# A transformer block on one core: bias rows spread by matmuls of ones, a new load order, a new order table and twenty idle matmuls where there were ten

## The chip, the core and the metric

The kernel runs on one core of a Trainium2 chip. A core has a matrix engine (TensorE, PE in the profile), a vector engine (VectorE, DVE), a scalar engine (ScalarE, ACT), a general engine (GpSimd, POOL) and a sync engine (SyncE, SP) that here only issues transfers. The metric is the device time of one execution in microseconds; lower is better. TensorE's clock has two levels, 1.2 and 2.4 GHz, and the profile shows which one was granted.

## The reference

```python
x = x + attn(layernorm(x), Wq, bq, Wk, bk, Wv, bv, Wo, bo)
x = x + ffn(layernorm(x), gate_w, up_w, down_w, gate_scale, up_scale, down_scale)
# x: (1, 1024, 256) f32, 16 heads of 16, rotary q and k, causal softmax
# xq = einsum('bse,fe->bsf', x, Wq) + bq       (the same for k and v)
# ffn: weights rounded to fp8 e4m3 and used in f32; silu(x@gate * gs) * (x@up * us), then @down * ds
```

All tensors are f32. A product of two f32 matrices is made here of a rounded high part (fp32r) and a low remainder each, and three of the four part products are added.

## The kernel before, in words

The 1024 rows are eight tiles of 128 (`T` = 8), in two chunks of four (`TC` = 4). For each tile t: `stats`, `mean`, `eps` on VectorE, `power` (1/sqrt) on GpSimd and `xn` on VectorE normalise it; `turn_xn` transposes it on TensorE; `xn_copy` (ScalarE) and `xn_low` (VectorE) take its high and low part out of PSUM; `qk` and `qk_low` project to q and k, `v` to v; `bias` and `bias_v` (VectorE) add the bias rows. Then come the rotary products (`rope` on GpSimd, `rope_cos` on VectorE or GpSimd), `rope_sum`, the split into parts (`high`, `low`) and four `turn_stack` transposes, whose results ScalarE or VectorE copies into `q_stack` and `k_stack`.

The attention weights are read as they lie in memory, 128 rows to a block, and transposed by `turn_w` (four 128x128 transposes for each of Wq, Wk, Wv, Wo); `w_copy` (ScalarE) writes the high part into `w_t` (`wo_t` for Wo) and `w_low` (VectorE) the low part. The first `qk` needs `w_low` of Wq and of Wk, the first `v` that of Wv.

After that come the scores for the row maxima (`max`, with a causal mask set by `set_mask`; reduced by `taken` on VectorE), the shifts, the scores again, `exp` on ScalarE, `mask` on GpSimd, `pv`, `turn_o` and `norm`, the output projection, the second layer norm, and the feed-forward part (`gate`, `up`, `down`). The gate, up and down weights are rounded beside the attention by VectorE and GpSimd.

The order on every engine is not written out by hand. `plan_steps` (line 265) gives each step an engine, a duration and what it comes after, with the planned landing of every load in a table `arrivals`; `Plan.solve` (line 158) places the steps one by one, choosing among those that can start within a `PATIENCE` of the first by urgency plus a number from the table `FAVOUR` (eight numbers for each kind of step). It also hands out the eight PSUM banks. Each engine then runs its list strictly in order. What the planner expects of durations and landings only sets the order; on the chip every step waits on semaphores.

The loads stand ahead of the lists and in a fixed order. SyncE issues x (tile 0), Wq, x (tile 1), the rotary tables of chunk 0 (cosine and sine), x (tiles 2 and 3), x (tiles 4 to 7), the tables of chunk 1, the causal mask, bo, Wo and the scales. ScalarE issues the identity, Wk, bq, bk, Wv and bv, and then loads its function table. A bias row of 256 numbers is read 128 times, once for each partition, into `bias_bc`.

`WARM_UP` names steps ahead of which TensorE runs idle matmuls: a 128x128 block of zeros (`warm`, a piece of `probs`) times 128x512 zeros in bf16 into PSUM bank 7, whose result nobody reads. Before, these are 8 ahead of the first `turn_w` and 2 ahead of `turn_xn` of tile 1.

## Time and profile before

| what | us |
|---|---|
| three runs: median (lowest to highest) | 233.44 (232.41 to 234.29) |
| the profiled execution: its own time | 231.95 |
| its span, first to last instruction | 230.2 |
| TensorE busy | 206.5 (90%) |
| VectorE busy | 183.7 (80%) |
| ScalarE busy | 133.9 (58%) |
| GpSimd busy | 121.6 (53%) |

The span is the part of the execution that the trace shows; 1.75 us lie around it. An engine's busy time leaves out waits and the issuing of transfers. The mean granted clock of TensorE is 0.973 of full speed. In the rows further below PE is TensorE, PEld its weight loads, "x8" a count of instructions merged into one row, and an idle time in brackets names what ended it.

### The profile page before, as it was taken

Reading aid. Unit: us, or ns where it says so; the run is one execution under the profiler, and the core shown is the slowest. Engines: PE = TensorE matmul, PEld = TensorE weight load, DVE = VectorE, ACT = ScalarE, POOL = GpSimd, SP = SyncE. Lnnn points to the kernel's source line nnn. Section 1 sums busy time; section 2 is a strip of 40 time slices with the busy share of each in tenths; the row PEclk is TensorE's granted clock in tenths of the full one; section 3 lists DMA queues with packets and bytes.
Section 4 is the critical chain, followed back from the end, with each engine's and each line's share of the span. In section 5 each row is a group of like instructions: output and inputs, shape, how many; then the busy total and the mean of one; then the engine's idle time right before and its main releaser. Section 6 shows DMA issues by size and latency. Waiting matters only on the chain.

```text
span 230.2 us, 4308 instructions
## 1 busy us (share of the span) xinstructions
PE 206.5 (90%) x1466; PEld 126.7 (55%) x1466; DVE 183.7 (80%) x324; ACT 133.9 (58%) x213; POOL 121.6 (53%) x147
## 2 busy tenths in 40 slices
PE   7496998799998998999999899999999899999970
PEld 3365777665863453444444344344444488888860
DVE  5489899999999799998888999899475079955712
ACT  2225286365575476476976668596898653564420
POOL 3059057894055368629535812773680414565654
PEclk9889799999999799999999999999999999999997
DMA  5960000000020001101102000101000000001102
GB/s 161 231 133 0 4 0 0 0 4 0 6 73 0 3 6 34 38 3 37 34 3 70 3 23 6 46 0 48 27 3 0 0 3 1 0 3 46 46 4 91
DMA packets 10085, 6.84 MB, mean 30 GB/s; under 512 B 4240, under 2 KB 10000, under 8 KB 10064
## 3 DMA queue, kind: packets, MB, share of 16 engines
q1 hardware_dynamic: 8944, 5.58, 8.5%
q10 hardware_dynamic: 1120, 0.98, 1.9%
q8 instruction: 13, 0.21, 0.4%
q14 instruction: 8, 0.07, 0.1%
HBM read 5.38 MB, written 1.05 MB: 28 GB/s over the span
## 4 chain that ended last, share of the span: by engine, by line
PE 59%; DVE 19%; issue 5%; POOL 5%; ACT 4%; DMA 4%; POOLq 1%; SPq 0%; DVEq 0%; ACTq 0%
PE ps L1232 11%; DVE maxes L1004 10%; PE ps L1272 9%; PE ps L1215 7%; PE ps L1195 7%; PE ps L1169 4%; PE ps L1283 3%; PE ps L1147 3%; ACT probs L848 3%; PE ps L1254 3%; DMA x_sb<-in_L_attn_x_dram 3%; PE ps L1179 2%; PE ps L1159 2%; DMA w_work<-in_L_ffn_up_w_dram 2%; PE ps L1203 1%
## 5 line engine op out<-in xcount | busy, mean ns | idle before, releaser
L848 ACT ACTIVATE probs<-ps 128x1024 f32<-128x1024 f32 (+3 forms) x96 | 74.9, 815 | 28.2 <-PE ps L1215 27.3
L1004 DVE TENSOR_REDUCE maxes<-ps 128x2 f32<-128x1024 f32 (+2 forms) x80 | 85.5, 1108 | 5.1 <-PE ps L1195 4.8
L1232 PE MATMUL ps<-probs,v_ones 128*32 128x512 f32 (+3 forms) x384 | 41.1, 506 | 0.3 <-POOL probs L785 0.2
L1215 PE MATMUL ps<-q_stack,k_stack 50*128 50x512 f32 (+3 forms) x192 | 36.9, 402 | 2.9 <-DVE maxes L1004 1.6
L1195 PE MATMUL ps<-k_stack,q_stack 48*128 48x512 f32 (+3 forms) x192 | 35.8, 400 | 1.6 <-DVE maxes L1004 1.1
L785 POOL TENSOR_SCALAR_AFFINE_SELECT probs<-probs 128x512 f32<-128x512 f32 x32 | 20.8, 655 | 26.3 <-ACT probs L848 26.3
L1215 PEld LDWEIGHTS ps<-q_stack,k_stack 50*128 50x128 f32 x192 | 18.7, 185 | 28.3 <-ACT probs L848 17.4
L1195 PEld LDWEIGHTS ps<-k_stack,q_stack 48*128 48x128 f32 x192 | 17.3, 187 | 16.8 <-issue 5.9
L793 POOL TENSOR_TENSOR fl<-fuse,fh 128x512 fp32r<-128x512 f32 x12 | 15.4, 1289 | 14.1 <-ACT fh L885 14.1
L1169 PE MATMUL ps<-ident_sb,parts 128*128 128x128 f32 x128 | 20.2, 287 | 1.4 <-DVE v_ones L946 1.1
L757 POOL TENSOR_TENSOR qk_sin<-w_work,sin_sb 128x256 f32<-128x256 f32 x16 | 17.0, 1085 | 6.7 <-DVE w_work L940 6.7
L768 POOL TENSOR_TENSOR w_work<-w_work 128x384 f32<-128x384 f32 (+1 forms) x14 | 12.5, 891 | 15.2 <-DVE w_work L985 15.2
L1169 PEld LDWEIGHTS ps<-ident_sb,parts 128*128 128x128 f32 x128 | 14.8, 145 | 4.6 <-DVE v_ones L946 1.3
L1179 PE MATMUL ps<-mask_bf,ident_bf 128*128 128x128 bf16 (+1 forms) x96 | 15.1, 239 | 1.5 <-DVE maxes L1004 0.8
L839 ACT CAST k_stack<-ps 128x512 fp32r<-128x512 f32 x16 | 9.3, 587 | 8.9 <-PE ps L1169 8.9
L879 ACT ACTIVATE tanh_sb<-ps,half_gate 128x512 f32<-128x512 f32 x12 | 8.3, 690 | 10.6 <-PE ps L1272 10.1
L1232 PEld LDWEIGHTS ps<-probs,v_ones 128*32 128x32 f32 x384 | 8.0, 108 | 11.0 <-issue 7.7
L1147 PE MATMUL ps<-w_t,xn_t 128*128 128x512 f32 x32 | 10.7, 463 | 3.5 <-DVE w_t L921 2.9
L1283 PE MATMUL ps<-w_down,fh 128*128 128x256 f32 x48 | 12.2, 288 | 1.0 <-POOL fl L793 1.0
L770 POOL TENSOR_TENSOR w_work<-w_work 128x384 f32<-128x384 f32 (+1 forms) x14 | 12.5, 892 | 1.1
L736 POOL TENSOR_TENSOR rstd<-var_eps,minus_half 128x1 f32<-128x1 f32 x8 | 5.2, 652 | 14.4 <-DVE var_eps L912 14.4
L835 ACT CAST parts<-qk_rot 128x512 fp32r<-128x512 f32 x16 | 9.1, 618 | 5.3 <-DVE qk_rot L965 5.3
(99 smaller groups left out, 367.4 us busy)
## 6 DMA issues: line engine op xcount, KB each, us to landing
out_dram<-out_sb SPq DMA_DIRECT2D x4, 256.0 KB, 2.1
...
w_work<-in_L_ffn_down_w_dram SPq DMA_DIRECT2D x6, 128.0 KB, 2.0
...
x_sb<-in_L_attn_x_dram SPq DMA_DIRECT2D x2, 128.0 KB, 4.1
w_in<-in_L_attn_Wq_dram SPq DMA_DIRECT2D x1, 256.0 KB, 3.6
w_in<-in_L_attn_Wk_dram ACTq DMA_DIRECT2D x1, 256.0 KB, 3.8
```

The lines of the kernel that those rows point to most:

```text
L757: last = nc.gpsimd.tensor_tensor(o[:, :, :, a], v[:, :, :, 1 - a], s[:, :, a].unsqueeze(1).to_broadcast([P, 2 * H, D // 2]), ALU.mult)
L785: nc.gpsimd.affine_select(out=block_, in_=block_, compare_op=ALU.is_ge, fill=0.0, base=0, pattern=[[0, G], [1, P]], channel_multiplier=-1) ...
L848: nc.scalar.activation(probs[:, k % PROBS, 2 * pair:2 * pair + 2, q0:C], ps[:, b0:b1 + 1:b1 - b0, q0:C], ACT.Exp, scale=SCALE).then_inc(ex ...
L1004: nc.vector.reduce_max(maxes[:, u % 2, k0 // C, col:col + 2 * ni].rearrange("p (i b) -> p b i", b=2), ps[:, bank:bank + 2, 0:ni * w].rearr ...
L1147: nc.tensor.matmul(ps[:, bank[0], :], xn_t[:, n % 4, 0, k, :], w_t[:, part, k, 0:2 * E], start=(part == 0 and k == 0), stop=False, skip_gr ...
L1169: last = nc.tensor.transpose(ps[:, bank[0], h * P:(h + 1) * P], parts[:, t % 2, b // 2, 2 * i:2 * i + 2, :].rearrange("p h r -> p (h r)"). ...
L1179: nc.tensor.matmul(ps[:, o, 0:ni * w].rearrange("p (i w) -> p i w", i=ni)[:, :, w - P:w], ident_bf[:, :], mask_bf[:, 0:ni, :], start=True, ...
L1195: last = nc.tensor.matmul(ps[:, bank[a], i * w:(i + 1) * w], half(q_stack, g, h, STACK)[:, t * P:(t + 1) * P], half(k_stack, g, h, STACK)[ ...
L1215: last = nc.tensor.matmul(ps[:, bank[i], q0:C], half(k_stack, g, h, ROWS)[:, j * P:(j + 1) * P], half(q_stack, g, h, ROWS)[:, c * C + q0:( ...
L1232: last = nc.tensor.matmul(ps[32 * h:32 * h + 32, o, q0:C], v_ones[:, j, (g * G + h) * (D + 1):(g * G + h) * (D + 1) + 32], probs[:, k % PR ...
L1272: last = nc.tensor.matmul(ps[:, bank[0], :], w[:, k, it * P:(it + 1) * P], xs[:, k, :], start=(k == 0 and a == 0), stop=(k == EK - 1 and a ...
L1283: last = nc.tensor.matmul(ps[:, o[i // 2], (i % 2) * E:(i % 2 + 1) * E], fs[:, n % 2, i * P:(i + 1) * P], w_down[:, it, :], start=(it == 0 ...
```

## The change

- The three bias rows are loaded once each, one after the other, into one partition of `probs` (`bias_row`), right behind the identity on ScalarE's queue. VectorE first sets a row of ones in the same partition. Two matmuls of a new kind of step, `spread`, multiply the column of ones by the bias row (bq and bk in 512 columns, bv in 256; plain f32), and ScalarE copies the two results into `bias_bc` (`bias_copy`).
- The attention weights are read two rows to a partition, so that one piece of a load is 2 KB and not 1 KB long. The transposed blocks then hold every second output column, and `w_copy` and `w_low` write them with a step of two.
- Wv moves from ScalarE's queue to SyncE's, behind x (tiles 2 and 3); Wo moves ahead of bo. The rotary tables of chunk 0 move from SyncE's queue to ScalarE's, behind its function table; those of chunk 1 move behind the causal mask.
- The table of planned landings, `PATIENCE` and all of `FAVOUR` are new, and so is the order of the steps on every engine.
- Idle matmuls: 4 ahead of the first `spread`, 6 ahead of `qk` 0, 3 ahead of `turn_xn` 1, 2 ahead of `qk` 1, 2 ahead of `qk` 2 and 3 ahead of `turn_stack` 0. That is 20 instead of 10. They are the same product as before, zeros by zeros; the identity is not among their operands.

```diff
 FAVOUR = {
-    'turn_w': (-5000, -5000, -300, -5000, 0, 0, 0, 10000),
+    'turn_w': (-1000, -5000, 5000, -1000, 1000, -3000, 5000, -3000),
...
-WARM_UP = {("turn_w", 0): 8, ("turn_xn", 1): 2}
+WARM_UP = {("spread", 0): 4, ("qk", 0): 6, ("turn_xn", 1): 3, ("qk", 1): 2, ("qk", 2): 2, ("turn_stack", 0): 3}
...
-    arrivals = {"x_in": [3250, 5600, 8200, 8200, 10400, 10400, 10400, 10400], "w_in": [4900, 5600, 9000, 13000],
-                "bias_in": [7200, 9500], "rope_in": [8000, 11500], "bo_in": [12500], "mask_in": [12000]}
+    arrivals = {"x_in": [3250, 5400, 6400, 6400, 8800, 8800, 8800, 8800], "w_in": [4400, 5000, 7200, 13000],
+                "bias_in": [3500], "rope_in": [9200, 13000], "bo_in": [14500], "mask_in": [10000]}
...
+    for i, (ns, copy_ns) in enumerate(((1300.0, 480.0), (440.0, 260.0))):
+        p.add(("spread", i), "tensor", ns, [("bias_in", 0)], banks=1)
+        p.add(("bias_copy", i), "scalar", copy_ns, [("spread", i)], frees=("spread", i))
...
-                sp.dma_start(w_in[:, n, :, :], (Wq, Wk, Wv, Wo)[n].rearrange("(b p) e -> p b e", p=P)
+                sp.dma_start(w_in[:, n, :, :], (Wq, Wk, Wv, Wo)[n].rearrange("(p b) e -> p b e", p=P)
...
             load_x(0)
             load_w(0)
             load_x(1)
-            load_rope(0)
             load_x(2)
+            load_w(2)
             load_x(3)
-            load_rope(1)
...
-            act.dma_start(w_in[:, 1, :, :], Wk.rearrange("(b p) e -> p b e", p=P)).then_inc(qkv_w_in[1], 16)
-            act.dma_start(bias_bc[:, 0:E], bq.rearrange("(a n) -> a n", a=1).to_broadcast([P, E])).then_inc(qk_bias_in, 16)
...
+            for i, b in enumerate((bq, bk, bv)):
+                act.dma_start(bias_row[:, i * E:(i + 1) * E], b.rearrange("(a n) -> a n", a=1)).then_inc(bias_in, 16)
+            act.dma_start(w_in[:, 1, :, :], Wk.rearrange("(p b) e -> p b e", p=P)).then_inc(qkv_w_in[1], 16)
             act.wait_ge(warm_set, 1)
             nc.scalar.activation(exp_of_zero[:, :], warm[0:1, 0:1], ACT.Exp)
+            for table, sb_table in ((cos_t, cos_sb), (sin_t, sin_sb)):
+                load_rope(act, table, sb_table, 0)
...
+                elif kind == "spread":
+                    pe.wait_ge(ones_set, 1)
+                    pe.wait_ge(bias_in, 48)
+                    o, w = BIAS_PARTS[n]
+                    nc.tensor.matmul(ps[:, bank[0], 0:w], ones_row[:, :], bias_row[:, o:o + w],
+                                     start=True, stop=True).then_inc(bias_spread, 1)
```

The first steps on TensorE, before. A name left of the arrow is what is written, right of it what is read: `probs` 128x512 is an idle matmul, `w_in` a transpose of weights, `w_work` the transpose of a normalised tile, `w_t,xn_t` 128x512 is `qk` (x4) or `qk_low` (x2), and 128x256 is `v`.

```order
L1120 MATMUL ps<-probs 128x512 x8
L1132 MATMUL ps<-ident_sb,w_in 128x128 x4
L1139 MATMUL ps<-ident_sb,w_work 128x128 x2
L1132 MATMUL ps<-ident_sb,w_in 128x128 x4
L1147 MATMUL ps<-w_t,xn_t 128x512 x4
L1120 MATMUL ps<-probs 128x512 x2
L1139 MATMUL ps<-ident_sb,w_work 128x128 x2
L1152 MATMUL ps<-w_t,xn_t 128x512 x2
L1132 MATMUL ps<-ident_sb,w_in 128x128 x4
L1147 MATMUL ps<-w_t,xn_t 128x512 x4
```

The same place now; L1153 is `spread`.

```order
L1135 MATMUL ps<-probs 128x512 x4
L1153 MATMUL ps<-probs 128x512
L1147 MATMUL ps<-ident_sb,w_in 128x128 x4
L1160 MATMUL ps<-ident_sb,w_work 128x128 x2
L1147 MATMUL ps<-ident_sb,w_in 128x128 x4
L1153 MATMUL ps<-probs 128x256
L1147 MATMUL ps<-ident_sb,w_in 128x128 x4
L1135 MATMUL ps<-probs 128x512 x6
L1168 MATMUL ps<-w_t,xn_t 128x512 x4
L1135 MATMUL ps<-probs 128x512 x3
L1160 MATMUL ps<-ident_sb,w_work 128x128 x2
L1135 MATMUL ps<-probs 128x512 x2
```

Both `spread` steps, the transposes of Wv and six idle matmuls now stand ahead of the first `qk`, and five idle matmuls stand between it and the second, where there were two.

On VectorE, the last rows ahead of the first `bias` (`w_work<-ps,bias_bc`), before; `xn_t` is `xn_low`, `w_work<-x_sb` is `xn`, `w_t` is `w_low`.

```order
L921 TENSOR_TENSOR w_t<-ps,w_t 128x2x256
L926 TENSOR_TENSOR xn_t<-ps,xn_t 128x256
L917 TENSOR_SCALAR w_work<-x_sb,mean_var,rstd 128x256
L904 BN_STATS stats<-x_sb 128x6
L909 BN_AGGR mean_var<-stats 128x2
L904 BN_STATS stats<-x_sb 128x6
L912 TENSOR_SCALAR var_eps<-mean_var 128x1
L909 BN_AGGR mean_var<-stats 128x2
L912 TENSOR_SCALAR var_eps<-mean_var 128x1
L926 TENSOR_TENSOR xn_t<-ps,xn_t 128x256
L940 TENSOR_TENSOR w_work<-ps,bias_bc 128x512
```

And now, from the third `w_low` on:

```order
L937 TENSOR_TENSOR w_t<-ps,w_t 128x2x2x128
L928 TENSOR_SCALAR var_eps<-mean_var 128x1
L933 TENSOR_SCALAR w_work<-x_sb,mean_var,rstd 128x256
L920 BN_STATS stats<-x_sb 128x6
L933 TENSOR_SCALAR w_work<-x_sb,mean_var,rstd 128x256
L925 BN_AGGR mean_var<-stats 128x2
L941 TENSOR_TENSOR xn_t<-ps,xn_t 128x256
L928 TENSOR_SCALAR var_eps<-mean_var 128x1
L941 TENSOR_TENSOR xn_t<-ps,xn_t 128x256
L920 BN_STATS stats<-x_sb 128x6
L941 TENSOR_TENSOR xn_t<-ps,xn_t 128x256
L955 TENSOR_TENSOR w_work<-ps,bias_bc 128x512
```

Ahead of the first `bias` VectorE now has two more `stats`, one more `mean`, one more `eps`, two more `xn`, one more `w_low` and one more `xn_low` than before. Further on, all `turn_stack` steps of tile 0 come behind `qk` of tile 4 on TensorE, where before they came behind `qk` of tile 2.

## Rows read from the trace of the kernel before

**Rows 1.** The page: each engine's busy time, share of the span, instructions.

```profile
PE 206.5 (90%) x1466; PEld 126.7 (55%) x1466; DVE 183.7 (80%) x324; ACT 133.9 (58%) x213; POOL 121.6 (53%) x147
```

**Rows 2.** Windows: from:to length, busy of each engine, granted clock, DMA share, GB/s.

```profile
0.00:14.60 14.60, 10.30 (x36) 6.12 (x37) 7.76 (x21) 3.98 (x8) 3.38 (x12) 0.88 0.80 204
14.60:28.00 13.40, 10.69 (x60) 8.36 (x59) 12.16 (x24) 5.06 (x10) 8.73 (x9) 0.87 0.08 5
28.00:160.00 132.00, 123.49 (x951) 67.75 (x949) 123.48 (x189) 86.28 (x132) 75.07 (x88) 0.99 0.07 19
160.00:230.20 70.20, 62.02 (x426) 44.46 (x422) 40.32 (x93) 38.58 (x64) 34.38 (x38) 0.98 0.05 18
```

**Rows 3.** Waits of VectorE, 0 to 28 us: total, times, longest.

```profile
DVE stats L904 <- DMA x_sb<-in_L_attn_x_dram: 4.6, 2, 2.4
DVE w_work L940 <- PE ps L1152: 0.8, 1, 0.8
```

**Rows 4.** The chain of waits at the start: start, length, what.

```profile
1.70 5.90 DMA x_sb<-in_L_attn_x_dram
...
9.65 2.04 PE ps L1147 x4
...
13.86 0.94 PE ps L1147 x4
...
23.44 2.05 PE ps L1169 x8
```

**Rows 5.** Timeline to 29 us: start, length, engine, line, what, count.

```profile
1.38 3.60 PE L1120 MATMUL ps<-probs 128*128 128x512 bf16 x8 [1.38 <-POOL probs L726]
...
2.26 0.45 ACTq L807 DMA_DIRECT2D bias_bc<-in_L_attn_bk_dram  x1
...
4.97 1.09 PE L1132 MATMUL ps<-ident_sb,w_in 128*128 128x128 f32 x4
...
6.10 0.59 ACT L821 CAST w_t<-ps 128x512 fp32r<-128x512 f32 x1 [0.58 <-PE ps L1132]
6.13 0.60 PE L1132 MATMUL ps<-ident_sb,w_in 128*128 128x128 f32 x4
...
8.19 0.66 DVE L921 TENSOR_TENSOR w_t<-ps,w_t 128x512 fp32r<-128x512 f32 x1
...
12.29 0.43 DVE L904 BATCH_NORM_STATS2 stats<-x_sb 128x6 f32<-128x256 f32 x1 [2.13 <-DMA x_sb<-in_L_attn_x_dram]
...
13.91 0.68 DVE L940 TENSOR_TENSOR w_work<-ps,bias_bc 128x512 f32<-128x512 f32 x1
...
14.51 0.41 DVE L917 TENSOR_SCALAR w_work<-x_sb,mean_var,rstd 128x256 f32<-128x256 f32 x1
...
28.36 1.28 PE L1169 MATMUL ps<-ident_sb,parts 128*128 128x128 f32 x8
```

**Rows 6.** Loads in the first 25 us: KB each, us from issue to landing.

```profile
x_sb<-in_L_attn_x_dram SPq DMA_DIRECT2D x2, 128.0 KB, 4.1
w_in<-in_L_attn_Wq_dram SPq DMA_DIRECT2D x1, 256.0 KB, 3.6
ident_sb<-in_ident_dram ACTq DMA_DIRECT2D x1, 64.0 KB, 2.6
```

**Rows 7.** Windows of half a microsecond, columns as in rows 2.

```profile
7.00:7.50 0.50, 0.00 (x0) 0.00 (x0) 0.00 (x0) 0.45 (x1) 0.00 (x0) 1.00 1.02 178
...
10.00:10.50 0.50, 0.50 (x2) 0.40 (x2) 0.15 (x1) 0.00 (x0) 0.00 (x0) 0.50 1.09 359
...
24.00:24.50 0.50, 0.50 (x4) 0.28 (x3) 0.50 (x2) 0.00 (x0) 0.00 (x0) 0.50 0.00 0
```

**Rows 8.** The chain later on: one `pv` step, f32, 512 columns.

```profile
159.11 1.00 PE ps L1232 x8
```

**Rows 9.** A window later on, columns as in rows 2.

```profile
70.00:80.00 10.00, 8.90 (x56) 3.73 (x53) 8.29 (x11) 4.69 (x7) 5.36 (x8) 0.83 0.00 2
```

**Rows 10.** VectorE's largest wait, 28 to 160 us: total, times, longest.

```profile
DVE maxes L1004 <- PE ps L1195: 4.8, 9, 1.6
```

194 lines of the change are left out of this document (101 added, 93 removed), and 14 rows, old and new, of the table FAVOUR.

## The prediction, on record before the changed kernel ran

> **What bounds the kernel now.** I read the page first, then windows of the whole span, then the waits of VectorE and the chain in the first 28 us, and last the timeline there, because that is where most of the change lies. The page says that TensorE is busy for 206.5 of 230.2 us and VectorE for 183.7 [rows 1]. The windows say that this is not one regime [rows 2]. From 28 to 160 us both stand at 123.5 of 132.0 us: they feed each other, and VectorE's largest wait there is 4.8 us for score matmuls [rows 10]. From 160 us on it is TensorE (62.0 of 70.2, with a tail in which it has nothing left), while VectorE has 40.3. Only the start is loose: by 28 us VectorE has worked 7.76 + 12.16 = 19.92 us, so it has stood idle for 8.1. Of these 4.6 us are two waits for tiles of x, and 0.8 us a wait for `qk_low` [rows 3]. Whatever VectorE gains in the start moves the stretch in which it is nearly always busy, and with it what follows.
>
> The first of those waits is the chain itself: tile 1 is issued at 1.70 and lands 5.90 us later [rows 4]. VectorE runs its list in order, so the `w_low` of Wq, whose input ScalarE had written by 6.10 + 0.59 = 6.69, starts only at 8.19, behind the statistics of tile 1 [rows 5]. The first `qk` then starts at 9.65 and takes 2.04 us where the second takes 0.94 in the same chain [rows 4]: in between the granted clock fell to 0.50 [rows 7].
>
> **The change part by part.**
>
> *Loads.* Three bias loads of 128 KB, 384 KB in all, become 3 KB, and the rotary tables leave SyncE's queue ahead of the tiles. The channel is full until 14.6 us (share 0.80, 204 GB/s) [rows 2]; 381 KB at that rate are 1.9 us of channel. For tile 1 the row is the other load of its size: the two have a median of 4.1 us and one took 5.90, so the other took 2.3 [rows 4, 6]. Wq, issued just ahead of tile 1 in both kernels, takes 3.6 for twice the bytes. I take 3.8 for tile 1, from the nearer of the two rows, Wq's: it lands at 5.5 and not at 7.6. The bounds are 2.3 (landing at 4.0) and 5.9 (nothing gained). Tiles 2 and 3 had the other half of the 4.6 us; they are needed only after two `w_low` now, near 8.5, and I take this wait as gone. That is 2.1 + 2.2 = 4.3 us of VectorE's idle time.
>
> *The spread.* It takes part of that back, because it stands ahead of the first weight transpose and TensorE runs in order. The last of the three bias rows is the fourth load on ScalarE's queue, whose fourth issue stands at 2.26 [rows 5]; at the identity's 2.6 us to land [rows 6] it is there at 4.8. Its own price has no row. The lower bound is an fp32r matmul of the same 512 columns, 0.94 / 4 = 0.24 us [rows 4]. The nearest row is `pv`, plain f32 like `spread`. The trace has 384 records for its 48 steps of four matmuls, two for each matmul, so eight records in 1.00 us are one step [rows 8]; its four matmuls write different partitions and run side by side, so one of 512 columns takes about 1.0. At half the clock it is 2.0, the upper bound. I take 1.8, near the upper bound, because eight idle matmuls at this place took 3.60 us, 0.45 each [rows 5], twice the 0.24 that 512 columns take later. So `spread` ends at 6.6, and the first `turn_w` starts at 6.6 instead of 4.97. The Trainium skill ("FP8 and Floating Point Precision", section TensorE Precision Notes) says that true FP32 takes four passes through the array. By that rule this matmul is four times the 0.45 of an idle one, 1.8 us, and the sum stays as it is.
>
> From there: transposes 0.6, a bias copy and a `w_copy` of 0.6 each on ScalarE [rows 5], and `w_low` of Wq from about 8.0, of Wk from about 8.9 to 9.5. VectorE has the statistics of tiles 1 and 2 in between and idles about 2 us. The two `w_low` so end where they ended before (9.5). The second `spread` and the six transposes and idle matmuls that follow lie on TensorE: the transposes of Wv wait for a bank that the first `w_low` frees, end at 9.5, and six idle matmuls at full clock (0.22 each) hold the first `qk` until 10.8. It then runs at full clock and ends at 11.8, as before (11.69).
>
> *The first bias.* Behind it stand three idle matmuls, tile 1's transposes, two idle ones, the second `qk`, transposes, a mask and `qk_low` 0: 0.65 + 0.3 + 0.45 + 0.95 + 0.3 + 0.2 + 0.45 = 3.3 us, by the 0.94 of four matmuls [rows 4], half of the 0.60 of four transposes [rows 5], and 0.2 as an estimate for the mask. The first `bias` starts at 15.2, against 13.91 [rows 5]: 1.3 us later. But VectorE has by then done more of its list, by its timeline: two `stats` (0.43), two `xn` and an `xn_low` of the same size (0.41), one `w_low` (0.66) [rows 5], and one `mean` and one `eps`, which I estimate at 0.3 together since they touch a few elements: 0.86 + 1.23 + 0.66 + 0.3 = 3.1 us in all. Net gain at this point: 3.1 - 1.3 = 1.8 us. GpSimd's rotary chain starts 1.3 us later; its cover is its own slack, 3.38 + 8.73 = 12.1 of 28 us busy [rows 2]; without it, 1.3 us would be the cost.
>
> *The second cold stretch.* At 23.44 eight transposes of the stacks take 2.05 us where they take 1.28 at 28.36; the clock stands at 0.50 [rows 4, 5, 7]. It fell in TensorE's gaps just ahead of them. Now `qk` 3 and 4 and three idle matmuls stand there. TensorE gains 0.8 us on these eight and as much on what follows at the low clock, and VectorE the idle time that this caused, its 0.8 us wait for `qk_low` and 0.2 more [rows 3]. I take 1.0.
>
> *What costs nothing.* Ten more idle matmuls at 0.22 are 2.2 us; apart from the ones priced above they lie in the 28.0 - 10.30 - 10.69 = 7.0 us in which TensorE is idle in the start [rows 2]. Two bias copies on ScalarE (9.0 of 28 us busy) are hidden except the one counted. The memset of the row of ones is 128 numbers. Weights written with a step of two: bounded by nothing and by one duration more, 3 x 0.66 us on VectorE; I take nothing, since the element count is the same.
>
> *The new order behind 28 us.* No row prices it. VectorE idles there for 8.5 us, TensorE as much [rows 2]; a new order can give back a part or add as much. I take nothing, and 1.5 us either way for the range.
>
> Sum: 1.8 + 1.0 = 2.8 us. The profiled execution took 231.95 us, so 229.15 for one like it. It lies 1.49 below the median of the runs shown; against that median the forecast is 233.44 - 2.8 = **230.6 us**.
>
> **The rivals.**
>
> *The clock stays low before the first qk (slower).* Only four idle matmuls open the kernel, and they end near 3.1 us; then TensorE waits for the bias rows. If the granted clock is at half when the six idle matmuls start, they take 6 x 0.45 = 2.7 us and not 1.3, the transposes and the second `spread` 1.0 more, the `qk` 2.04, the five idle ones 2.2 and not 1.1, the second `qk` 1.9: 1.4 + 1.0 + 1.1 + 1.1 + 1.0 = 5.6 us more for the first bias. That turns the gain of 2.8 into a loss of 2.8: 236.2. It decides from a granted clock of 0.50 at 9.5 us. For it: the clock was at 0.50 at 10.0 after TensorE had stood still from 6.7 to 9.65 [rows 7]. Against it: in the same rows it still reads 1.00 at 7.0, and the new gaps are shorter. The Trainium skill ("TensorE: Matmul & The Clock Gate", section PE-mode transpose) says that transposes do not count as busy for the clock gate; by it this rival is likelier, since between 6.6 and 9.5 there is little else. The trace does not bear it out so far: the transposes at 4.97 took 1.09 us and those at 6.13 only 0.60 [rows 5]; the clock rose while they ran, though behind eight idle matmuls. Chance 0.13.
>
> *The gain is absorbed.* From 28 us on TensorE is as busy as VectorE, and if the new order lets them wait 2 us more for each other, or the last stretch starts with more left for TensorE, the start is worth nothing: 232.5 to 234. For it: equal busy shares in rows 2. Chance 0.22.
>
> *More than the start.* Between 70 and 80 us the clock is at 0.83 and VectorE idles 1.7 us [rows 9]. If the new order avoids that and half of the 4.8 us that VectorE waits for scores, the time is 230.6 - 1.7 - 2.4 = 226.5. Nothing in the rows says which way the order falls. Chance 0.15.
>
> **How the numbers follow.** The forecast has 0.50; its own range takes in the bounds. Tile 1 at 4.0 adds nothing, because `w_low` waits for the late transposes anyway; at 7.6 it takes 0.5 away. `spread` at 0.24 adds 1.5, at 2.0 it takes 0.2 away. The order behind 28 us has 1.5 either way. Taken as independent (root of the squares) that is 2.1 us more gain or 1.6 less: 228.5 to 232.2. About 1% (2.3 us) is what a measurement of this kernel tells from no change, so the border lies at 231.1. Faster by over 1%: 0.8 of the forecast's 0.50 and all of 0.15, 0.55. Within 1%: the rest of the forecast and the absorbed gain, 0.32. Slower: 0.13. The range of 226.5 to 234.5 leaves out the slower rival and a part of the case beyond the start.
>
> **What would show it.** Right: tile 1 lands by 5.8; the first weight transpose starts between 6.0 and 7.0; `spread` takes 1.5 to 2.0 us; the first `qk` starts at about 10.8, takes about 1.0 us and the granted clock stands at 1.00 from there to 28 us; VectorE idles 5 to 5.5 us in the first 28 and not 8.1. Wrong: a clock of 0.50 in the first `qk`, a first `bias` later than 17 us, or VectorE idling over 10 us between 28 and 160.

## The result

The changed kernel is slower. Its four runs took 237.42 to 247.44 us, median 242.6; beside them the kernel before took 233.84. The ratio to before is 1.024, with an interval of 1.015 to 1.034; it leaves out the runs that a low clock made longer (here two of four, 244.89 and 247.44 us), which is why it is smaller than the ratio of the medians. The forecast was 230.6, range 226.5 to 234.5.

The profiled execution took 240.31 us against 231.95, and its span is 8.1 us longer. The page's line of busy times (compare [rows 1]):

```profile
span 238.3 us, 4340 instructions
...
PE 213.6 (90%) x1479; PEld 130.0 (55%) x1480; DVE 187.0 (78%) x325; ACT 134.6 (56%) x215; POOL 121.9 (51%) x147
```

The same windows as in [rows 2], same columns:

```profile
0.00:14.60 14.60, 12.09 (x31) 6.18 (x32) 7.92 (x21) 4.75 (x9) 4.03 (x13) 1.00 0.76 180
14.60:28.00 13.40, 13.21 (x71) 9.43 (x71) 10.74 (x22) 3.72 (x9) 8.19 (x8) 1.00 0.00 1
28.00:160.00 132.00, 119.41 (x912) 68.32 (x910) 124.36 (x188) 81.89 (x128) 72.83 (x86) 0.97 0.06 18
160.00:238.30 78.30, 68.94 (x470) 46.06 (x470) 43.99 (x96) 44.23 (x70) 36.90 (x42) 0.97 0.06 18
```

TensorE's busy time includes what a lower clock or half pace stretches. Behind 28 us TensorE is busy for 188.35 us (119.41 + 68.94), where before it was 185.51 (123.49 + 62.02 [rows 2]), and idle for 21.95 us, where before it was 16.69. The 8.1 us of the span are these two differences, 2.8 and 5.3.

By 28 us VectorE has worked 18.66 us, 1.3 less than before, though all its waits for x are gone. Its waits there now (answering to [rows 3]):

```profile
DVE w_work L933 <- PE ps L1160: 3.2, 1, 3.2
DVE w_t L937 <- ACT w_t L834: 3.0, 3, 2.2
```

Both are waits for TensorE, the second through ScalarE's copy. Its timeline (start, length; answering to [rows 5]) shows why:

```profile
1.38 1.89 PE L1135 MATMUL ps<-probs 128*128 128x512 bf16 x4 [1.38 <-POOL probs L739]
...
4.40 2.04 PE L1153 MATMUL ps<-probs 1*128 1x512 f32 x2 [1.13 <-DMA probs<-in_L_attn_bv_dram]
...
6.38 1.11 PE L1147 MATMUL ps<-ident_sb,w_in 128*128 128x128 f32 x4
...
7.79 1.11 PE L1147 MATMUL ps<-ident_sb,w_in 128*128 128x128 f32 x4
...
8.83 1.22 PE L1153 MATMUL ps<-probs 1*128 1x256 f32 x2
...
9.98 1.11 PE L1147 MATMUL ps<-ident_sb,w_in 128*128 128x128 f32 x4
...
10.89 2.77 PE L1135 MATMUL ps<-probs 128*128 128x512 bf16 x6
...
13.10 2.27 PE L1168 MATMUL ps<-w_t,xn_t 128*128 128x512 f32 x4
...
16.87 1.16 PE L1168 MATMUL ps<-w_t,xn_t 128*128 128x512 f32 x4
```

Four transposes take 1.11 us where they take 0.60 at full pace [rows 5], six idle matmuls 2.77, and the first `qk` 2.27 where the second takes 1.16. Read from these equal groups, TensorE works at half pace from 4.40 to about 15 us, and everything there stands in one chain. The first `bias` starts at 19.02, not 13.91:

```profile
19.02 0.69 DVE L955 TENSOR_TENSOR w_work<-ps,bias_bc 128x512 f32<-128x512 f32 x1
```

### The profile page after: what moved, and what is told of

It reads as the page before. It is cut to its first block, busy times and chain, and to the rows that moved or that the text cites. A ratio compares the mean times of both kernels' runs of the same rounds, so it can differ in the third digit from the quotient of the medians.

```text
span 238.3 us, 4340 instructions
## 1 busy us (share of the span) xinstructions
PE 213.6 (90%) x1479; PEld 130.0 (55%) x1480; DVE 187.0 (78%) x325; ACT 134.6 (56%) x215; POOL 121.9 (51%) x147
## 4 chain that ended last, share of the span: by engine, by line
PE 51%; DVE 26%; issue 10%; POOL 5%; ACT 3%; DMA 2%; POOLq 1%; ACTq 1%; DVEq 0%
DVE maxes L1019 14%; PE ps L1293 8%; PE ps L1253 7%; PE ps L1236 6%; PE ps L1216 6%; PE ps L1190 4%; PE ps L1304 3%; PE ps L1168 2%; PE ps L1275 2%; ACT probs L863 2%; PE ps L1200 2%; PE ps L1135 2%; POOL fl L806 2%; DVE w_work L994 1%; PE ps L1224 1%
## 5 line engine op out<-in xcount | busy, mean ns | idle before, releaser
L1236 PE MATMUL ps<-q_stack,k_stack 50*128 50x512 f32 (+3 forms) x192 | 36.0, 395 | 5.5 <-DVE maxes L1019 4.8
L1216 PE MATMUL ps<-k_stack,q_stack 48*128 48x512 f32 (+3 forms) x192 | 36.4, 407 | 1.1 <-ACT probs L863 0.8
L1216 PEld LDWEIGHTS ps<-k_stack,q_stack 48*128 48x128 f32 x192 | 17.7, 188 | 15.2 <-ACT probs L863 7.3
L1081 DVE SCALAR_TENSOR_TENSOR gated<-tanh_sb,ps 128x512 f32<-128x512 f32 x12 | 8.2, 686 | 13.8 <-ACT tanh_sb L894 13.8
L770 POOL TENSOR_TENSOR qk_sin<-w_work,sin_sb 128x256 f32<-128x256 f32 x16 | 17.4, 1111 | 1.9 <-DVE w_work L955 1.9
L1200 PE MATMUL ps<-mask_bf,ident_bf 128*128 128x128 bf16 (+1 forms) x96 | 15.6, 245 | 1.5 <-DVE maxes L1019 0.5
L894 ACT ACTIVATE tanh_sb<-ps,half_gate 128x512 f32<-128x512 f32 x12 | 8.3, 691 | 11.5 <-PE ps L1293 11.5
L1091 DVE SCALAR_TENSOR_TENSOR fuse<-gated,half_gu,ps 128x512 f32<-128x512 f32 x12 | 8.9, 744 | 6.1 <-PE ps L1293 3.9
L854 ACT CAST q_stack<-ps 128x512 fp32r<-128x512 f32 x13 | 7.5, 586 | 9.2 <-PE ps L1190 9.2
L1200 PEld LDWEIGHTS ps<-mask_bf,ident_bf 128*128 128x128 bf16 x96 | 7.0, 99 | 10.0 <-issue 3.5
```

Of the source, the lines that this page charges most:

```text
L770: last = nc.gpsimd.tensor_tensor(o[:, :, :, a], v[:, :, :, 1 - a], s[:, :, a].unsqueeze(1).to_broadcast([P, 2 * H, D // 2]), ALU.mult)
L1200: nc.tensor.matmul(ps[:, o, 0:ni * w].rearrange("p (i w) -> p i w", i=ni)[:, :, w - P:w], ident_bf[:, :], mask_bf[:, 0:ni, :], start=True, ...
L1216: last = nc.tensor.matmul(ps[:, bank[a], i * w:(i + 1) * w], half(q_stack, g, h, STACK)[:, t * P:(t + 1) * P], half(k_stack, g, h, STACK)[ ...
L1236: last = nc.tensor.matmul(ps[:, bank[i], q0:C], half(k_stack, g, h, ROWS)[:, j * P:(j + 1) * P], half(q_stack, g, h, ROWS)[:, c * C + q0:( ...
```

## The theories

*Start.* The chain on TensorE (four idle matmuls, a wait for the bias rows, the spread, transposes, the second spread, six idle matmuls, `qk`) delays the first `bias` by 5.1 us at half pace, and a kernel whose VectorE is nearly always busy from there on passes that on. *Order.* The new order behind the start costs by itself: it makes TensorE wait longer, whatever the start. *Loads.* Wk and Wv, now issued later, are the cause. A first `bias` at the same time does not mean the same work done, since the new order puts 3.1 us more of VectorE's work ahead of it; so it is used below as a landmark within one order, and between orders with that caution.

## Experiments

In each, the time is the median (lowest to highest) and the ratio that to the kernel before on the same chip, where the record has one; "span" is that of the profiled execution alone. Executions of one kernel differ, the changed kernel's spans from 235.6 to 244.7, so the difference of two spans counts only beside the ratios or with rows that repeat from kernel to kernel.

### More idle matmuls at the head, and Wk earlier

```diff
-WARM_UP = {("spread", 0): 4, ...
+WARM_UP = {("spread", 0): 8, ...
```

> The changed kernel with 8 idle matmuls ahead of the first spread and not 4, all else as changed. Theory C (the cold start: with 4 the clock never rises before the first qk ends, and the late first bias carries the loss): the slow pace ends near 6 us as before, the six idle matmuls take about 1.3 us and not 2.8, the first qk about 1.0 and not 2.3, the first bias starts near 15.5 and not at 19.0, and the time falls by 3 to 4 us against the changed kernel, to about 236.5. Theory O (the new order table behind the start carries the loss): the start gets faster in the same way, but the time falls by under 1 us. Theory R (one-row matmuls and transposes keep the clock down whatever stands ahead): no change of pace before 15 us, 240.

244.1 us (239.9 to 247.7). The spread fell to 1.12 us and the first transposes to 0.66, but then TensorE waited 1.16 us for Wk, and the pace was at half again from there:

```profile
4.91 1.12 PE L1153 MATMUL ps<-probs 1*128 1x512 f32 x2
5.96 0.66 PE L1147 MATMUL ps<-ident_sb,w_in 128*128 128x128 f32 x4
...
7.99 0.84 PE L1147 MATMUL ps<-ident_sb,w_in 128*128 128x128 f32 x4 [1.16 <-DMA w_in<-in_L_attn_Wk_dram]
8.76 1.22 PE L1153 MATMUL ps<-probs 1*128 1x256 f32 x2
9.91 1.12 PE L1147 MATMUL ps<-ident_sb,w_in 128*128 128x128 f32 x4
10.81 2.77 PE L1135 MATMUL ps<-probs 128*128 128x512 bf16 x6
13.02 2.27 PE L1168 MATMUL ps<-w_t,xn_t 128*128 128x512 f32 x4
```

The first `bias` came at 18.90. Eight idle matmuls at the head are not enough, and these runs were no faster than the changed kernel's. The same with Wk issued ahead of the bias rows:

```diff
+            act.dma_start(w_in[:, 1, :, :], Wk...).then_inc(qkv_w_in[1], 16)
             for i, b in enumerate((bq, bk, bv)):
...
-            act.dma_start(w_in[:, 1, :, :], Wk...).then_inc(qkv_w_in[1], 16)
```

> The changed kernel with 8 idle matmuls ahead of the first spread and Wk issued ahead of the three bias rows on ScalarE's queue. With 8 idle matmuls alone the pace rose at 5.9 us and fell again while TensorE waited 1.16 us for Wk (landed 7.9). Theory C1 (the late Wk breaks the warm start): Wk lands near 6, the pace stays full through the second spread and the six idle matmuls (1.3 us), the first bias comes near 15, and the time is 236 to 238. Theory C2 (transposes and one-row matmuls do not keep the clock up, whatever the gap): the second spread, the transposes of Wv and the six idle matmuls are at the low pace again, first bias near 18, 240 or more.

244.1 us (241.2 to 246.1). The wait for Wk went, one of 1.68 us for the bias rows came, and the first `bias` stood at 18.98. The spread still took 1.09 us, but the transposes behind it 0.90, 1.06 and 1.12 with no wait between them, and the six idle matmuls 2.77. Late Wk is not the cause by itself.

### The six idle matmuls left out; both spreads later

```diff
-WARM_UP = {("spread", 0): 4, ("qk", 0): 6, ...
+WARM_UP = {("spread", 0): 4, ...
```

> The changed kernel without the six idle matmuls ahead of the first qk. Theory I (they are on the chain and cost their 2.8 us): the first qk starts 2 to 2.6 us earlier, still at the low pace (2.3 us), and the pace rises later in the list; net 0 to 2 us less. Theory W (they are what lifts the clock for all that follows): the second qk and what follows are at the low pace as well, the first bias is not earlier, and the time is the same or up to 2 us more.

237.4 us (237.0 to 245.4), ratio 1.020 (1.014 to 1.027), span 235.8. The `qk` started at 11.06, still took 2.06, and the first `bias` came at 16.89, 2.1 us sooner; the span fell by 2.5. In this place the six idle matmuls delay the first `bias`: they stand in the chain and do not restore the pace. What that is worth in time is less sure: the three runs compared took 237.0 to 237.6 us, the changed kernel's two 237.4 and 240.3.

Both spreads behind `turn_xn` 1 (with their copies):

```diff
+        pe_list.remove(("spread", i))
...
+    at_xn = pe_list.index(("turn_xn", 1))
+    pe_list[at_xn + 1:at_xn + 1] = [("spread", 0), ("spread", 1)]
```

> The changed kernel with both spreads moved from ahead of the first weight transpose to behind turn_xn 1 (their ScalarE copies with them), everything else in the changed order, the four idle matmuls ahead of the first weight transpose. Theory S (the spreads at the low pace, 3.2 us on TensorE's chain, are the cost): the first weight transpose starts near 4.5 and not at 6.4, the first qk near 10 and not at 13.1, the first bias near 16 and not at 19, and the time falls by about 3 us to 236 or 237. Rival L (the loads of Wk and Wv set the pace then): the first qk gains under 1.5 us and the time 1 us or less.

243.3 us (237.7 to 247.1), ratio 1.030 (1.017 to 1.043), span 236.0. The first `qk` started at 11.42 and took 2.21; the spreads took 1.55 at 14.45 and held up the first `qk_low`, so the first `bias` came at 18.47. Moving the spreads alone behind the slow stretch brings the first `bias` forward by 0.5 us.

### Idle matmuls between the short steps

```diff
+WARM_UP = {("spread", 0): 8, ("turn_w", 0): 3, ("turn_w", 1): 3, ("spread", 1): 2, ("turn_w", 2): 2,
+           ("turn_xn", 1): 3, ("qk", 1): 2, ("qk", 2): 2, ("turn_stack", 0): 3}
```

> The changed kernel with its idle matmuls laid between the short steps of the start: 8 ahead of the first spread, 3 ahead of turn_w of Wq, 3 ahead of turn_w of Wk (inside the wait for Wk), 2 ahead of the second spread, 2 ahead of turn_w of Wv, none ahead of the first qk; everything else as it is. If transposes and one-row products do not keep TensorE at full pace but idle matmuls do, the second spread takes about 0.6 us and not 1.2, turn_w of Wk and Wv 0.6 and not 1.1, and the four matmuls of the first qk 0.9 to 1.2 us and not 2.3; the first bias comes near 17.0 and the time is 2 us below that with 8 idle matmuls alone (242). If it was the wait for Wk that lets the pace fall whatever fills it, the qk takes 2.3 us again and nothing is gained.

239.8 us (236.1 to 242.8), ratio 1.021 (1.010 to 1.032), span 234.3. The pace is whole everywhere:

```profile
8.77 0.69 PE L1154 MATMUL ps<-probs 1*128 1x256 f32 x2
...
9.84 0.60 PE L1148 MATMUL ps<-ident_sb,w_in 128*128 128x128 f32 x4
10.19 1.17 PE L1169 MATMUL ps<-w_t,xn_t 128*128 128x512 f32 x4
```

The first `bias` came at 14.98, 4 us sooner than in the changed kernel, with 28 idle matmuls in all and not 20. So the delay of the first `bias` came from the half pace and from the six idle matmuls that ran at it.

This is also the start that the prediction wrote down for the changed kernel: first `qk` at 10.19 (10.8 forecast), first `bias` at 14.98 (15.2), a granted clock of 1.00 until 28 us, and VectorE idle for 28.00 - 22.80 = 5.2 us there (5 to 5.5 forecast). Yet the kernel is 2.1% slower than before. Its windows:

```profile
0.00:28.00 28.00, 26.27 (x139) 17.57 (x141) 22.80 (x54) 11.02 (x22) 15.77 (x25) 1.00 0.39 95
28.00:160.00 132.00, 119.40 (x909) 66.40 (x908) 124.45 (x183) 81.97 (x127) 70.72 (x83) 0.97 0.07 19
160.00:234.30 74.30, 65.08 (x442) 44.35 (x441) 39.99 (x90) 41.57 (x67) 35.49 (x39) 0.97 0.05 17
```

Behind 28 us TensorE is busy for 184.48 us, 3.9 less than in the changed kernel and 1.0 less than before: the start is repaired. But it is idle for 21.82 us there, just as in the changed kernel (21.95), and 5.1 more than before (16.69). The span fell by 4.0 us against the changed kernel's profiled execution; the runs compared fell only from 237.4 and 240.3 us to 236.1 and 238.7. What is left is the order's, as shown further below.

### The kernel before, started late

34 and then 48 idle matmuls ahead of its first `qk`:

```diff
-WARM_UP = {("turn_w", 0): 8, ("turn_xn", 1): 2}
+WARM_UP = {("turn_w", 0): 8, ("qk", 0): 34, ("turn_xn", 1): 2}
```

> The kernel before, with 34 idle matmuls ahead of its first qk, which moves the first bias from 13.9 to about 19 us, where the changed kernel has it, and nothing else. Theory C (the late first bias carries the loss, whatever the order): the time rises by 4 to 5 us to 238. Theory A (a late start is absorbed behind, as VectorE has slack): it rises by under 2 us. What lies between this and the changed kernel belongs to the order behind the start.

> The kernel before, with 48 idle matmuls more ahead of the first qk, so that its first bias stands where that of the changed kernel stands, at about 19 us (with 34 it stood at 16.3 against 13.9, and the time was 3.2 us longer). It splits the loss into start and order. If the start explains the whole loss (the late start is passed on one to one and the order behind it is worth nothing), this kernel takes what the changed one takes: 238 to 240 us, and the landmarks (last taken, last exp) are 5 us later than before. If the order behind the start has its own share, this kernel stays 2 to 4 us below the changed one's best runs only by the difference of the first bias, and its runs do not scatter from 237 to 247 as those of the changed kernel do: expected then is 237 to 239 with a scatter under 3 us.

With 34: 236.2 us (234.3 to 238.2), ratio 1.013 (1.005 to 1.021), first `bias` 16.3, not at 19 as meant, span 234.3. With 48: 238.6 (237.5 to 241.0), ratio 1.030 (1.021 to 1.039), span 235.8:

```profile
19.05 0.68 DVE L940 TENSOR_TENSOR w_work<-ps,bias_bc 128x512 f32<-128x512 f32 x1
```

The first `bias` is 5.1 us late, the span 5.6: in the old order a late start is passed on in full. This does not price the changed kernel's start, though both have the same first `bias`: by 28 us VectorE has worked 15.94 us in this kernel and 18.66 in the changed one, which has 3.1 us more of its list ahead of the first `bias`. Behind 28 us TensorE is busy for 190.42 us here and for 188.35 there, but idle for 17.38 here and for 21.95 there. The two kernels are about equally slow for different reasons.

### Single parts of the change on the kernel before

The new places of the idle matmuls alone:

```diff
-WARM_UP = {("turn_w", 0): 8, ("turn_xn", 1): 2}
+WARM_UP = {("turn_w", 0): 4, ("qk", 0): 6, ("turn_xn", 1): 3, ("qk", 1): 2, ("qk", 2): 2, ("turn_stack", 0): 3}
```

> The kernel before with the idle matmuls in the new places: 4 ahead of the first weight transpose and not 8, then 6, 3, 2, 2 and 3 at qk 0, turn_xn 1, qk 1, qk 2 and turn_stack 0. Theory C: the first 10 us are at the low pace, six idle matmuls take 2.7 us behind the early transposes, the first qk about 2.2; but here they start at about 7.5, so the first bias is about 1 to 2 us later than before, and the time is 234 to 237. Theory O: within 1 us of before.

233.4 us (231.9 to 239.0), ratio 1.002 (0.998 to 1.007). Here the six fall into TensorE's wait ahead of the first `qk`. They take 2.09 us and not 2.77, and the `qk` then takes 1.16 us and not 2.04; the first `bias` stands at 14.14. Neutral.

The new loads alone (order and idle matmuls untouched, bias rows still read 128 times):

```diff
-                ... .rearrange("(b p) e -> p b e", p=P)
+                ... .rearrange("(p b) e -> p b e", p=P)
...
             load_x(1)
-            load_rope(0)
             load_x(2)
+            load_w(2)
```

> The kernel before with the new load order and the two-row weight loads, its own order, its own idle matmuls and the bias rows still read 128 times. Both theories: tile 1 of x lands by 5 and not at 7.6, both waits of VectorE for x (4.6 us) go, and the gain is 1 to 3 us, 231 to 232.5. If nothing is gained, the waits were hidden.

234.6 us (232.1 to 244.5), ratio 1.012 (1.004 to 1.020). In the profiled execution, a run of 244.47 us with a mean clock of 0.913, the wait for tiles 2 and 3 is gone, but the one for tile 1 is not:

```profile
DVE stats L907 <- DMA x_sb<-in_L_attn_x_dram: 2.4, 1, 2.4
```

Its statistics start at 7.57, the first transposes at 6.07, after Wq, and the first `bias` at 14.27. In this execution, with the bias rows still read 128 times, the new load order does not bring tile 1 forward.

The ones-matmuls (products of ones by a bias row) alone, in TensorE's gap ahead of the first `qk`, bias rows behind Wk:

```diff
+    at_w = pe_list.index(("turn_w", 1))
+    pe_list[at_w + 1:at_w + 1] = [("spread", 0), ("spread", 1)]
+    at_copy = act_list.index(("w_copy", 1))
+    act_list[at_copy + 1:at_copy + 1] = [("bias_copy", 0), ("bias_copy", 1)]
```

> The kernel before with the ones-matmuls alone: the bias rows are loaded once each behind Wk, the two spreads stand in TensorE's order behind turn_w of Wk, where TensorE waited 2 us for the first qk, and their copies behind that of Wk on ScalarE. Loads, order and idle matmuls as before. If the spread costs only where it stands ahead of work (as at the head of the changed kernel), the two take 1.5 to 1.8 us in that gap, the first qk starts within 0.3 us of before and the time is 232 to 234 us, no change. If it costs the clock too (one-row products let the pace fall), the first qk takes 2 us and not 1, the first bias is 1 us later and the time 234 to 235. If the 384 KB of the repeated reads had held up other loads, the kernel is faster by up to 1 us.

**229.2 us** (228.9 to 229.6), ratio 0.986 (0.981 to 0.991), faster than both kernels. The gain is larger than any of the three cases expected. VectorE's waits for x and TensorE's start:

```profile
DVE stats L921 <- DMA x_sb<-in_L_attn_x_dram: 1.1, 2, 0.6
```

```profile
7.21 1.55 PE L1155 MATMUL ps<-probs 1*128 1x512 f32 x4
8.78 1.16 PE L1170 MATMUL ps<-w_t,xn_t 128*128 128x512 f32 x4
```

The wait of 4.6 us [rows 3] is 1.1 with the loads in their old order: the bias reads had held x up. How much of the 1.4% comes from that, and how much from the filled gap, was not separated. The spreads fill the gap in which the pace used to fall, the first `qk` takes 1.16, and the first `bias` starts at 11.51, 2.4 us sooner; the span is 2.3 shorter, 227.9.

### The same spread at the head

First spread ahead of all, behind four idle matmuls, bias rows ahead of Wk; otherwise the 229.2 us kernel:

```diff
+    pe_list[0:0] = [("spread", 0)]
+    act_list[0:0] = [("bias_copy", 0)]
...
+WARM_UP = {("spread", 0): 4, ("turn_xn", 1): 2}
```

> The kernel before with the spread of bq and bk at the head of TensorE's order, behind 4 idle matmuls and not 8, and the bias rows ahead of Wk, as in the changed kernel; the second spread stays behind turn_w of Wk. Order of all else and loads as before. It prices the place of the spread. If TensorE's pace is the cause (four idle matmuls, then one-row products and transposes at half pace), the spread takes 2.0 us, turn_w 1.1, the first qk 1.7 to 2.3 us and not 1.2, and the first bias comes at 14 to 15.5 and not 11.5: 232 to 234 us. If the place makes no difference, 229 to 230.

234.8 us (232.4 to 239.8), ratio 1.006 (1.001 to 1.012), span 234.2. The spread takes what it took in the changed kernel, and so does the rest of the chain:

```profile
5.20 2.04 PE L1157 MATMUL ps<-probs 1*128 1x512 f32 x2 [1.93 <-DMA probs<-in_L_attn_bv_dram]
7.17 1.11 PE L1151 MATMUL ps<-ident_sb,w_in 128*128 128x128 f32 x4
...
11.05 2.05 PE L1172 MATMUL ps<-w_t,xn_t 128*128 128x512 f32 x4 [0.34 <-DVE w_t L940]
```

First `bias` 15.37 and not 11.51. The place of one step, with four idle matmuls less ahead of it and the bias rows loaded ahead of Wk, turns a gain of 1.4% into a loss of 0.6%.

### Loads, idle matmuls and the stretch to 28 us, on the 229.2 us kernel

The new loads, by the same diff as above:

> The kernel before with the spreads in the gap and, on top, the changed loads: two rows to a partition, Wv on SyncE's queue behind x (tiles 2 and 3), the rotary tables of chunk 0 on ScalarE's, the rest in the new order; order of the steps and idle matmuls as before. With the repeated bias reads gone, VectorE waits only 1.1 us for x. If the gain forecast for the loads came in truth from those 384 KB alone, the new load order is worth nothing more: 229 to 230 us. If Wq and Wk with 2 KB pieces land earlier, the first qk starts up to 0.5 us sooner: 228.5. If Wv now lands behind x and holds turn_w of Wv up (in the changed kernel Wv was issued late), 230 to 232.

232.5 us (227.7 to 236.1), ratio 0.983 (0.971 to 0.994), which rests on two runs. In the profiled one Wq came late (transposes at 6.03), the pace stayed at half and the first `bias` came at 15.52; the lowest, 227.71, is the lowest time of this study. Whether the new loads are better on average is not settled.

Ten idle matmuls at the head:

```diff
-WARM_UP = {("turn_w", 0): 8, ("turn_xn", 1): 2}
+WARM_UP = {("turn_w", 0): 10, ("turn_xn", 1): 2}
```

> The kernel before with the spreads in the gap, and 10 idle matmuls ahead of turn_w of Wq and not 8. With 8 the two turn_w took 1.09 and 1.05 us and the spreads 1.55, all at half pace, and the first qk followed at once (8.78). Two more idle matmuls delay turn_w of Wq by 0.5 to 0.9 us; if they bring TensorE to full pace, the steps take 0.6, 0.6 and 1.1, which gives 1.3 us back: first qk at 8.4 to 8.8, time 228.5 to 229.2. If the steps stay at half pace the kernel is 0.5 to 0.9 us slower: 229.8.

231.0 us (228.0 to 231.8), ratio 0.987 (0.979 to 0.995). (The expectation misreads one row: 1.55 us is what both spreads take at full pace, as here with 1.52; at half pace, in the kernel with the new loads above, they took 2.92.) The start did better than hoped: transposes 0.63 and 0.60, first `qk` at 7.95, first `bias` at 10.57. The time did not follow: between 60 and 110 us the granted clock was 0.90 and not 0.97, and the span is 229.3.

Three idle matmuls ahead of the first `turn_stack`:

```diff
+WARM_UP = {("turn_w", 0): 8, ("turn_xn", 1): 2, ("turn_stack", 0): 3}
```

> The kernel before with the spreads in the gap (229.2 us) and the 3 idle matmuls ahead of the first turn_stack, the only idle matmuls of the change that stand inside the second stretch at a low clock (14 to 28 us, mean granted clock 0.88). The forecast credited them, with those ahead of qk 1 and 2, with 1.0 us. If they lift the clock there, the mean clock of 14 to 28 us is 0.95 or more and the time is 228.3 to 228.9. If VectorE and GpSimd set the pace there, the clock rises and the time stays at 229.2 within 0.3.

230.6 us (228.3 to 233.8), ratio 0.984 (0.978 to 0.991). The stretch to 28 us is at full clock, VectorE works 13.67 us in it and not 12.70, and the span is 227.9 as without them. Windows of this kernel (columns as in rows 2):

```profile
14.00:28.00 14.00, 12.13 (x81) 9.52 (x81) 13.67 (x26) 7.13 (x14) 9.19 (x10) 1.00 0.01 2
60.00:110.00 50.00, 45.97 (x360) 22.78 (x358) 45.03 (x64) 30.51 (x48) 29.68 (x38) 0.93 0.07 22
```

Without them the first window has a clock of 0.88 and the second 0.97. What was won by 28 us was given back by 110: VectorE had worked 99.8 us by then, and 100.0 without them.

### The order

The old `FAVOUR` and `PATIENCE` on the changed kernel's loads and planned landings:

```diff
-    'turn_w': (-1000, -5000, 5000, -1000, 1000, -3000, 5000, -3000),
+    'turn_w': (-5000, -5000, -300, -5000, 0, 0, 0, 10000),
...
```

> The changed kernel with the order tables of before (FAVOUR and PATIENCE), all else as changed, the planned landings and the idle matmuls too. Theory O: close to before, 233 to 235. Theory C: still cold in the start, first bias near 18, total 237 to 240. Its order is a mix (the planner sees the new landings), so a worse number alone would not speak against O.

253.7 us (252.4 to 254.0), ratio 1.092 (1.086 to 1.097). From 28 to 160 us VectorE works 111.85 us (124.36 in the changed kernel), with 16.7 us of waits for score matmuls. Behind 28 us TensorE is idle for 28.9 us. The planner sees the new landings, so this is a third order and tells nothing on the old one, only that a table and the landings it was made for belong together.

The new order without the spreads (bias rows read 128 times again, behind Wk):

```diff
+    for i in range(2):
+        order["tensor"].remove(("spread", i))
+        order["scalar"].remove(("bias_copy", i))
...
+WARM_UP = {("turn_w", 0): 8, ("turn_xn", 1): 3, ("qk", 1): 2, ("qk", 2): 2, ("turn_stack", 0): 3}
```

> The changed kernel without the ones-matmuls: the bias rows are read 128 times each as before, behind Wk on ScalarE's queue, the two spreads and their copies are dropped out of the order with nothing else moved, 8 idle matmuls stand ahead of turn_w of Wq and none ahead of the first qk. The start is then that of before in the changed order. Expected: turn_w of Wq at 5.4, first qk between 9.5 and 11, first bias at 15 to 16. If the start is the whole loss, the time is 233 to 235 us, within 1% of before. If the order behind it costs 2 to 3 us by itself, it is 236 to 238 although the first bias is only 1.5 us later than before.

244.4 us (239.7 to 247.1). The order has the transposes of Wv ahead of the first `qk`, and Wv landed late: TensorE waited 4.88 us for it, and the first `bias` stood at 18.3. Not the clean start that was meant.

The new order on the 229.2 us kernel, nothing else changed: `FAVOUR`, `PATIENCE` and `arrivals` of the change, the spreads put back into the gap.

> The kernel before with the spreads in TensorE's gap (229.2 us) and, on top, the order of the changed kernel; loads, idle matmuls and the place of the spreads are those of the 229.2 us kernel. It prices the order by itself. In three runs so far the changed order stood 2.5 to 3 us above what its first bias explains, with TensorE waiting 8.3 us between 60 and 160 us against 4.7 before (pv for the row maxima 4.3, for neg_max 2.3). If that is the order's own price, the span is that of the 229.2 us kernel, plus the delay of the first bias (the changed order has turn_w of Wv ahead of the first qk, so 1 to 3 us), plus 2.5 to 3: 233 to 236 us. If those waits only moved slack about and the loss came from the late weights, it is 229 to 232.

241.8 us (241.8 to 243.7), ratio 1.039 (1.031 to 1.046), above the expected range. All four runs had a mean clock below 0.95 (0.933 to 0.944), so the ratio is not the order's price alone. Wv again held the first `qk` (10.78, at 2.04), first `bias` 18.54. (The expectation misnames a step: the waits of 4.3 us are those of the second scores, for PSUM banks that the row maxima free, and not of `pv`.)

The same with Wv's three steps moved behind the first `qk`, and 10 idle matmuls:

```diff
+    for steps, step, behind in ((pe_list, ("turn_w", 2), ("turn_xn", 1)), (act_list, ("w_copy", 2), ("xn_copy", 1)),
+                                (order["vector"], ("w_low", 2), ("xn_low", 0))):
+        steps.remove(step)
+        steps.insert(steps.index(behind) + 1, step)
```

> The kernel of the last order run (loads of before, spreads in the gap, changed order, 241.8 us) with two differences: turn_w of Wv, its copy and its w_low stand behind turn_xn 1, xn_copy 1 and xn_low 0, and not ahead of the first qk, and 10 idle matmuls stand ahead of turn_w of Wq. The first qk should then start at 8 to 9 us at full pace, as in the kernel with 10 idle matmuls (7.95; 231.0 us). If the changed order is bad only at its head (it made the first qk wait for Wv), the time is 230 to 232. If its part behind 60 us costs 2.5 us or more by itself, it is 233.5 to 236 us with TensorE waiting about 8 us between 60 and 160 us.

241.2 us (236.6 to 245.5). It missed too: VectorE's list has the statistics of tile 2 ahead of `w_low` of Wk, and waited for that tile, so the first `qk` started at 10.84 and the first `bias` at 19.97. The head of the new order fits only the landings it was made for.

What the order costs behind the start can be read from TensorE's idle time behind 28 us (the length of the windows less its busy time in them). It does not follow the clock: the new loads alone have 16.1 at a mean clock of 0.913 and before has 16.7 at 0.973.

| kernel | order | first `bias` | TensorE idle behind 28 us | span | ratio |
|---|---|---|---|---|---|
| spread in the gap | old | 11.5 | 16.7 | 227.9 | 0.986 |
| before | old | 13.9 | 16.7 | 230.2 | 1 |
| 34 idle ahead of `qk` 0 | old | 16.3 | 16.7 | 234.3 | 1.013 |
| 48 idle ahead of `qk` 0 | old | 19.1 | 17.4 | 235.8 | 1.030 |
| idle between the steps | new | 15.0 | 21.8 | 234.3 | 1.021 |
| without the six | new | 16.9 | 21.5 | 235.8 | 1.020 |
| spreads later | new | 18.5 | 21.6 | 236.0 | 1.030 |
| changed kernel | new | 19.0 | 22.0 | 238.3 | 1.024 |

The other kernels in the old order have 16.1 (new loads alone), 16.3 (new loads on the 229.2 us kernel; spread at the head), 16.4 (ten idle matmuls at the head), 16.6 (new idle matmuls alone) and 16.8 (three ahead of the first `turn_stack`). The two new-order kernels with eight idle matmuls at the head have 22.0 and 21.9, those on the loads of before 19.4 to 21.2. So in the old order neither the loads nor the spreads nor the idle matmuls lengthen this time, and in the new order it is long with a first `bias` at 15.0 as with one at 19.0. The order exchanged alone, on the 229.2 us kernel, brings 2.7 us (19.4 for 16.7); with its own landings it is 5.3 us in the changed kernel. By this count the order has 5.3 us of the 8.1 and the start 2.8. The timed ratios alone, with intervals of about 1% either way, would leave the division open, and all three other parts together in the old order were not run.

The longer waits of TensorE show up in these rows, from 60 to 160 us, changed kernel, and then the 48-idle kernel (old order):

```profile
PE ps L1236 <- DVE maxes L1019: 4.3, 10, 1.0
PE ps L1224 <- DVE neg_max L1033: 2.3, 2, 1.9
```

```profile
PE ps L1215 <- DVE maxes L1004: 1.6, 5, 0.5
PE ps L1195 <- DVE maxes L1004: 0.9, 2, 0.7
```

All such waits sum to 8.3 us against 4.9, and to the same 8.3 in the kernel with idle matmuls between the steps. And VectorE's own work is 187.0 us against 183.1, or 184.6 in the 229.2 us kernel, which has the same steps; `qk_rot` (the rotary sum) takes 7.2 us for 5.8, and the group that makes `neg_max`, which TensorE waits for, takes twice as long (changed kernel, then the 48-idle kernel):

```profile
L1032 DVE TENSOR_SCALAR neg_max<-max_all 128x16 fp32r<-128x16 f32 x4 | 2.4, 611 | 0.1
```

```profile
L1017 DVE TENSOR_SCALAR neg_max<-max_all 128x16 fp32r<-128x16 f32 x4 | 1.2, 294 | 0.1
```

Why these short operations take longer where the new order puts them was not tried. A low clock also came more often with the new order: of 37 runs in the new order (the kernel with the old table left out) 20 had a mean granted clock below 0.95, of 108 in the old order 13. The changed kernel's run of 247.44 us is one of them (0.923); that of 244.89 us had 0.953.

## Why the prediction was wrong

The forecast of 230.6 us was 12.0 below the median of 242.6; between the two profiled executions there is a loss of 8.4 us where a gain of 2.8 was forecast. Two of its steps failed, and with the first one mended the kernel was still slow. By its own steps:

- *Loads: 4.3 us of VectorE's idle time.* The waits went, and tile 1's statistics started at 5.21 (forecast 5.5). They came mostly from the repeated bias reads: with those alone gone they fall from 4.6 to 1.1 us, and with the load order alone changed VectorE still waited 2.4 us for tile 1. The step held, but by 28 us nothing of it was left: waits for TensorE took its place.
- *The spread.* 2.04 us from 4.40 (forecast 1.8 from 4.8), first `turn_w` at 6.38 (forecast 6.6). This step held in its size, but the 2.04 us are half pace, and the next step took that to end with the spread. At full pace the same product takes 1.12 us.
- *"Six idle matmuls at full clock (0.22 each) hold the first `qk` until 10.8. It then runs at full clock."* **This step failed.** The second spread took 1.22 us, the transposes of Wv 1.11, the six idle matmuls 2.77 and not 1.3, the `qk` 2.27 and not 1.0. It started at 13.10 and its matmuls ended at 15.4 and not 11.8. That is the whole of the missing 3.8 us at the first `bias` (19.0 for 15.2) but 0.2 (the forecast's own terms, 11.8 + 3.3, give 15.1). The text had it as a rival with its mechanism (half pace from the spread on, six idle matmuls of 0.45), priced at 236.2, and gave it 0.13, because transposes at 4.97 and 6.13 had sped up in the trace. They stood behind eight idle matmuls; in the changed kernel there were four, and a wait of 1.13 us behind them.
- *Net gain of 1.8 at the first bias.* By 28 us VectorE had done 1.3 us less than before and not 1.8 more, and TensorE had 2.8 us more left. With the pace repaired VectorE had done 2.9 us more (22.80 for 19.93), as the forecast wanted, and TensorE had 1.0 us less left.
- *The second cold stretch: 1.0 us.* It went from the profile (clock 1.00 to 28 us), but where it was removed by itself, on the 229.2 us kernel, nothing was gained: the span stayed at 227.9.
- *The new order behind 28 us: nothing, and 1.5 us either way.* **This step failed too.** Behind 28 us TensorE was idle for 22.0 us and not 16.7: 5.3 us, more than three times the bound. The kernel with idle matmuls between the short steps shows what it means: it has the start that was forecast and is still 2.1% slower than before (interval 1.0 to 3.2), where the forecast was 1.2% faster. Why the order lengthens the waits is open beyond the rows above.
- *The rivals.* The slow one came true in its mechanism, half pace until the first `qk` has ended, and gave the right direction, but its 236.2 counts the start alone: 5.6 us for the first `bias` against a gain of 2.8. Measured are 3.8 us past the forecast 15.2. Its sign did not come: the granted clock read 1.00 in the first `qk`, and it was the other sign, a first `bias` later than 17 us, that told. The absorbed gain (chance 0.22, 232.5 to 234) came true in its mechanism as well: the engines wait longer for each other, and the last stretch starts with more left for TensorE, 68.94 us and, with the start repaired, 65.08, where it was 62.02. The forecast held the two apart; they came together.

The Trainium skill ("TensorE: Matmul & The Clock Gate", section PE-mode transpose) says that transposes do not count as busy for the clock gate. The trace agrees: from 4.40 to 10.89 us TensorE, with spreads and transposes, waited 0.28 us for a load and otherwise worked, and it stayed at half pace, and with idle matmuls laid between the same steps it ran them at full pace. With both spreads moved later only transposes stood there (1.09 us for four, 2.12 for eight) and the pace stayed at half as well, but TensorE waited 0.20 and 1.21 us between them; no run separates the transposes from such waits. The prediction set it aside for one row.
